# Pool does the last two softplus steps of the second direction and z's gate product; the last z block moves one unit later

## The edit

For the second direction Pool does parts 2 and 3 of softplus (dt and du), and VectorE keeps parts 0 and 1, which now come up to two units earlier. For both directions ScalarE writes tanh + 1 of z into an SBUF tile (one more Copy for each block), and Pool multiplies it into z/2, where VectorE did both in one instruction from PSUM. ScalarE's tanh of the last z block comes after the decays of unit 15 instead of after those of unit 14. Pool no longer waits for VectorE at unit 10. The diff, without the renamed semaphores:

```diff
@@ -69,10 +69,11 @@
 AT_TANH, AT_X, AT_PROJ_PE, AT_PROJ, AT_STEP_PE, AT_STEP, AT_RATIO = 2, 2, 2, 4, 3, (5, 5, 6), 7
 PE_ROWS = 2
 AT_SQUARE = (8, 10)
-AT_SOFTPLUS = ((1, 1, 2, 2), (8, 9, 10, 10), (11, 12, 13, 14))
-POOL_WAITS = (1, 2, 10)
+AT_SOFTPLUS = ((1, 1, 2, 2), (8, 8, 8, 8), (10, 11, 12, 13))
+POOL_PARTS = (2, 3)
+POOL_WAITS = (1, 2)
 IN_SBUF = 7
-AT_Z_PE, AT_Z, AT_ZS = ((1, 6, 8), (10, 11, 13)), ((3, 8, 9), (11, 12, 14)), ((3, 9, 10), (12, 13, 15))
+AT_Z_PE, AT_Z, AT_ZS = ((1, 6, 8), (10, 11, 13)), ((3, 8, 9), (11, 12, 15)), ((3, 8, 9), (14, 15, 17))
 AT_OUT_PE, AT_OUT_NEXT = 14, (17, 19)
 
 
@@ -360,7 +361,7 @@
-        s_xp, s_st, s_z, s_out = stage("xproj", "act"), stage("step", "act", "dve"), stage("z", "dve"), stage("out", "dve")
+        s_xp, s_st, s_z, s_out = stage("xproj", "act"), stage("step", "act", "dve"), stage("z", "act"), stage("out", "dve")
...
@@ -666,12 +669,12 @@
             s_z.wait_filled(sp, 2 * DC - 1)
             w2_load(EARLY_SLOTS + 1)
             w1_load(EARLY_SLOTS + 2)
-            sp.wait_ge(du_ready, 4)
+            sp.wait_ge(du2_ready, 2)
             sp.wait_ge(dA_ready, UNITS)
             sp.wait_ge(summed, AT_OUT_PE + 1)
             w2_load(EARLY_SLOTS + 2)
             w1_load(EARLY_SLOTS + 3)
-            s_z.wait_taken(sp, 2 * DC - 1)
+            sp.wait_ge(z_ready, 2 * DC)
             sp.wait_ge(times_b, ALL_UNITS - 3)
             sp.wait_ge(times_c, ALL_UNITS - 3)
             w2_load(EARLY_SLOTS + 3)
@@ -767,6 +770,22 @@
                             ident[0:NE, at:at + 16:2].unsqueeze(2).broadcast_to([NE, HALF_GROUPS, IMAGES])))
             own.wait()
             pool.nop().then_inc(const_ready, 1)
+            def gate_ready(k):
+
+                s_z.wait_taken(pool, k)
+                v = zs[k // DC][:, k % DC, :]
+                pool.tensor_tensor(v, tanh_t[:, k % DC, :], v, ALU.mult).then_inc(z_ready, 1)
+
+            def later_part(n, some, part):
+
+                t, u = dt[1][:, some], du[1][:, some]
+                if part == 2:
+                    pool.wait_ge(part_ready, n)
+                    pool.tensor_tensor(t, t, relu_t[:, some], ALU.add).then_inc(dt2_ready, 1)
+                else:
+                    pool.wait_ge(dt2_ready, n)
+                    pool.tensor_tensor(u, t, xconv[1][:, some], ALU.mult).then_inc(du2_ready, 1)
+
             for at in range(ALL_UNITS - DVE_UNITS):
                 s, c, p = unit(at)
                 if c == 0:
@@ -782,6 +801,13 @@
                     if half < n - 1:
                         ins.then_inc(pool_half, 1)
                 ins.then_inc(times_c, 1)
+                for k in range(2 * DC):
+                    if at == AT_ZS[k // DC][k % DC]:
+                        gate_ready(k)
+                for n, some in ((1, slice(0, 1)), (2, slice(1, 3))):
+                    for part in POOL_PARTS:
+                        if at == AT_SOFTPLUS[n][part]:
+                            later_part(n, some, part)
 
 
             s_out.wait_filled(pool, 0)
@@ -909,7 +935,12 @@
                 i = DC * s + c
                 s_z.wait_filled(act, i)
                 own.then(act.activation(zs[s][:, c, :], place(s_z, i), ACT.Copy, scale=0.5))
-                act.activation(place(s_z, i), place(s_z, i), ACT.Tanh, scale=0.5).then_inc(z_tanh, 1)
+                own.then(act.activation(place(s_z, i), place(s_z, i), ACT.Tanh, scale=0.5))
+                if s == 0:
+                    act.wait_ge(x_ready, DC + c + 1)
+                else:
+                    act.wait_ge(z_ready, c + 1)
+                act.activation(tanh_t[:, c, :], place(s_z, i), ACT.Copy, bias=1.0).then_inc(s_z.taken["act"], 1)
 
             def step_out(s, c):
                 i, b_c = DC * s + c, dt_b[s][:, c:c + 1]
@@ -934,7 +965,7 @@
 
             def du_out(k):
 
-                act.wait_ge(du_ready, (1, 2, 2, 3, 4, 4)[k])
+                act.wait_ge(du_ready if k < DC else du2_ready, (1, 2, 2)[k % DC])
                 act.wait_ge(times_b, max(QUADS * k, PE_ROWS))
                 act.activation(bank(DU_BANK, 128, 0, T), du[k // DC][:, k % DC, :], ACT.Copy).then_inc(du_copied, 1)
 
@@ -972,7 +1003,7 @@
 
                 s, c, p = unit(at)
                 lo = 1 - s
-                act.wait_ge(dt_ready, 2 * s + (1, 2, 2)[c])
+                act.wait_ge(dt_ready if s == 0 else dt2_ready, (1, 2, 2)[c])
                 act.wait_ge(a_neg_ready, 2)
                 if at == IN_SBUF:
                     s_cv.wait_taken(act, 2 * DC - 1)
@@ -1230,14 +1261,14 @@
                 STT(xconv[s][:, c, :], tanh_t[:, c, :], 1.0, xconv[s][:, c, :], ALU.add, ALU.mult)\
                     .then_inc(x_ready, 1)
 
-            def z_silu(s, c):
-                dve.wait_ge(z_tanh, DC * s + c + 1)
-                STT(zs[s][:, c, :], place(s_z, DC * s + c), 1.0, zs[s][:, c, :], ALU.add, ALU.mult)\
-                    .then_inc(s_z.taken["dve"], 1)
-
             def softplus_part(s, some, n, part):
 
-                if part == 0:
+                if s > 0 and part == 1:
+                    dve.wait_ge(squares_ready, 2 * n + 2)
+                    own.wait()
+                    STT(dt[s][:, some], g_t[:, some], ATANH[1][0], dt[s][:, some], ALU.add, ALU.mult)\
+                        .then_inc(part_ready, 1)
+                elif part == 0:
                     dve.wait_ge(squares_ready, 2 * n + 1)
                     own.step(STT(dt[s][:, some], dt[s][:, some], ATANH[0][0], e_t[:, some], ALU.add, ALU.mult))
                 elif part == 1:
@@ -1307,7 +1338,7 @@
                     .then_inc(scanned, 1)
 
             def gating(k):
-                s_z.wait_taken(dve, k)
+                dve.wait_ge(z_ready, k + 1)
                 dve.wait_ge(summed, QUADS * (k + 1))
                 v = zs[k // DC][:, k % DC, :]
                 TT(v, y_of(k), v, ALU.mult).then_inc(gated, 1)
@@ -1325,7 +1356,7 @@
                     x_half(1, 1)
                 for n, (s, some) in enumerate(((0, slice(1, 3)), (1, slice(0, 1)), (1, slice(1, 3)))):
                     for part in range(4):
-                        if at == AT_SOFTPLUS[n][part]:
+                        if at == AT_SOFTPLUS[n][part] and (n == 0 or part not in POOL_PARTS):
                             softplus_part(s, some, 1 + n, part)
                 if at < 2:
                     times_B(at + 1)
@@ -1337,12 +1368,8 @@
                 if at in POOL_WAITS:
                     own.wait()
                     if at > 1:
-                        dve.wait_ge(*((x_ready, 2 * DC) if at == 2 else (du_ready, 3)))
+                        dve.wait_ge(x_ready, 2 * DC)
                     dve.nop().then_inc(pool_may_go, 1)
-                for s in range(2):
-                    for c in range(DC):
-                        if at == AT_ZS[s][c]:
-                            z_silu(s, c)
                 if at >= QUADS + 1 and (at - 1) % QUADS == 0:
                     gating((at - 1) // QUADS - 1)
             for at in range(ALL_UNITS - DVE_UNITS, ALL_UNITS):
```

More of the change, by code:

```diff
@@ L395, in build_tower @@
                     if at == AT_Z_PE[s][c]:
-                        beside(s_z, "dve")
+                        beside(s_z, "act")
             if at == AT_PROJ_PE:
@@ L505, in build_tower @@
         xh_ready, offset_added = sem("xh_ready"), sem("offset_added")
-        x_tanh, x_ready, z_tanh = sem("x_tanh"), sem("x_ready"), sem("z_tanh")
+        x_tanh, x_ready = sem("x_tanh"), sem("x_ready")
         pool_may_go, pool_half = sem("pool_may_go"), sem("pool_half")
         ratio_ready, squares_ready = sem("ratio_ready"), sem("squares_ready")
+        dt2_ready, du2_ready, z_ready = sem("dt2_ready"), sem("du2_ready"), sem("z_ready")
+        part_ready = sem("part_ready")
         dt_ready, du_ready, du_copied = sem("dt_ready"), sem("du_ready"), sem("du_copied")
```

## The computation

```python
xz = jnp.einsum('bld,ed->ble', x, W_in)
xc, z = jnp.split(xz, 2, axis=-1)
xconv = jax.nn.silu(conv_b + sum(conv_w[:, k] * xp[:, k:k + L, :] for k in range(K)))
proj = jnp.einsum('bld,ed->ble', xconv, W_x)
dtr, Bt, Ct = ...
dt = jax.nn.softplus(jnp.einsum('blr,dr->bld', dtr, W_dt) + b_dt)
# scan over l:
#   h = exp(dt * A) * h + (dt * xconv) * B;  y = sum over the 16 states of h * C
y = (y + xconv * D) * jax.nn.silu(z)
return jnp.einsum('bld,ed->ble', y, W_out)
```

## The kernel as it stood

| what | before |
|---|---|
| time, median of 3 runs | 418.71 us (415.73 to 420.5) |
| profiled execution: its time, span of its slowest core | 416.51 us, 414.8 us |
| spans of the 8 cores | 406.1 to 414.8 us |
| PE busy | 321.2 us (77%) |
| DVE busy | 169.7 us (41%) |
| ACT busy | 117.2 us (28%) |
| POOL busy | 85.3 us (21%) |
| Pool's products (L781) | 24, 43.1 us, mean 1803 ns |
| VectorE's scans (L1306) | 23 listed, 40.9 us, mean 1780 ns |
| DMA | 94.79 MB, mean 229 GB/s |

### Its profile

One profiled execution on the slowest core, in us unless ns is written; L12 is line 12 of the kernel. 1 busy time (PEld: TensorE's weight loads), 2 busy tenths in 40 slices (PEclk: granted clock), 3 DMA queues, 4 the chain that ended last, 5 costly groups with the idle time before them and its releaser, 6 DMA issues.

```text
span 414.8 us, 6873 instructions; the slowest of 8 cores (406.1 to 414.8 us)
## 1 busy us (share of the span) xinstructions
PE 321.2 (77%) x2754; PEld 253.3 (61%) x2754; DVE 169.7 (41%) x370; ACT 117.2 (28%) x314; POOL 85.3 (21%) x138
## 2 busy tenths in 40 slices
PE   6979787395799888984865575447696898899997
PEld 6868676395686455643541342233592896689996
DVE  0756999959964111010000000001379556606101
ACT  1857598535403111010000000001142002335230
POOL 1911456636701000000000000001364103000000
PEclk9995969979999999998896886898896999999999
DMA  7969975999996899999999999999999200000000
GB/s 180 273 198 247 299 277 196 255 312 335 344 330 249 234 323 320 346 333 332 339 346 340 340 342 334 344 342 263 217 223 238 67 0 2 2 0 2 0 2 15
DMA packets 17579, 94.79 MB, mean 229 GB/s; under 512 B 3940, under 2 KB 5451, under 8 KB 9484
## 3 DMA queue, kind: packets, MB, share of 16 engines
q1 hardware_dynamic: 17548, 94.35, 73.6%
HBM read 94.15 MB, written 0.20 MB: 227 GB/s over the span
## 4 chain that ended last, share of the span: by engine, by line
PE 37%; DMA 18%; DVE 15%; issue 7%; SPq 6%; ACT 4%; POOL 1%; DVEq 0%; ACTq 0%
PE ps L1595 35%; DMA arena<-in_e_w 18%; SPq L602 3%; DVE arena L1306 3%; SPq L595 2%; DVE arena L1298 2%; ACT ps L990 2%; PE ps L1603 1%; PE ps L1844 1%; POOL arena L781 1%; DVE arena L577 1%; ACT arena L1041 1%; SPq L607 1%; DVE stats L1165 1%; DVE arena L1465 0%
## 5 line engine op out<-in xcount | busy, mean ns | idle before, releaser
L1595 PE MATMUL ps<-arena 128*32 128x192 f32 (+14 forms) x1936 | 195.8, 402 | 70.0 <-issue 36.0
L1595 PEld LDWEIGHTS ps<-arena 128*32 128x32 f32 (+11 forms) x1936 | 140.0, 136 | 110.6 <-issue 93.1
L1430 DVE TENSOR_TENSOR arena<-ps,arena 128x48 f32<-128x48 f32 x32 | 6.6, 208 | 136.8 <-PE ps L1844 136.1
L1595 PE MATMUL ps<-arena,ident 128*128 128x196 f32 (+2 forms) x220 | 52.0, 388 | 11.7 <-POOL arena L781 8.0
L1595 PE MATMUL ps<-ident 128*128 128x128 f32 x438 | 57.1, 284 | 1.6 <-POOL ident L732 1.6
L1595 PEld LDWEIGHTS ps<-ident 128*128 128x128 f32 x438 | 53.6, 197 | 4.8 <-issue 2.9
L1595 PEld LDWEIGHTS ps<-arena,ident 128*128 128x128 f32 (+2 forms) x220 | 42.4, 214 | 19.3 <-POOL arena L781 11.0
L781 POOL TENSOR_TENSOR arena<-arena 128x784 f32<-128x784 f32 (+1 forms) x24 | 43.1, 1803 | 48.1 <-DMA arena<-bc_rows 19.8
L1041 ACT ACTIVATE arena<-arena 128x48 f32<-128x48 f32 x32 | 7.2, 243 | 136.8 <-DVE arena L1430 136.6
L1306 DVE TENSOR_TENSOR_SCAN arena<-ps,arena 128x784 f32<-128x784 f32 x23 | 40.9, 1780 | 1.7 <-ACT ps L990 1.7
L990 ACT ACTIVATE ps<-arena 128x192 f32<-128x192 f32 x92 | 33.3, 410 | 9.9 <-DVE arena L1306 9.8
(11 more groups left out here) (207 smaller groups left out, 193.4 us busy)
## 6 DMA issues: line engine op xcount, KB each, us to landing
arena<-in_e_w SPq DMA_DIRECT2D x63, 1152.0 KB, 27.0
arena<-bc_rows SPq DMA_DIRECT2D x8, 784.0 KB, 9.3
arena<-in_mlp_w SPq DMA_DIRECT2D x10, 576.0 KB, 13.7
arena<-in_e_w SPq DMA_DIRECT2D x2, 576.0 KB, 38.1
arena<-in_patches SPq DMA_DIRECT2D x2, 294.0 KB, 5.5
arena<-in_tok_w SPq DMA_DIRECT2D x2, 288.0 KB, 4.2
arena<-in_fwd_w_in SPq DMA_DIRECT2D x1, 576.0 KB
arena<-in_bwd_w_in SPq DMA_DIRECT2D x1, 576.0 KB
```

The source lines that it names most:

```text
L1595: return pe.matmul(dst, lhsT, rhs, start=start, stop=stop)
```

## Timing with the edit

Change in run time: -1.1%.

The changed kernel took 412.67 us, median of 4 runs (411.31 to 415.17), against 418.77 us (415.73 to 420.5) for the kernel before on the same chip: a ratio of 0.9886, 95% interval 0.9845 to 0.9926, or 4.8 us less (3.1 to 6.5). On another chip, with more runs of both, the same two kernels gave 0.9918 (0.9886 to 0.995), or 3.4 us less (2.1 to 4.8). The prediction was 2.8 us less, with 415.9 us as the time and a range that began at 412.5 us: the median lies 0.2 us inside it.

What follows compares the result with a forecast made beforehand. It took the scan stage, ending near 117 us with VectorE nearly always busy up to a 4.39 us stall, as what counts: 3.9 + 0.3 - 1.4 = 2.8 us earlier, so 418.7 - 2.8 = 415.9 us, between 412.5 and 419.5.

Steps and rivals of the forecast that it cites:

- The wait for TensorE goes, and du made by Pool becomes what the copy waits for: 3.9 us: Scan stage, unit 15: Pool's du ends near 86.1 us, VectorE could resume 0.4 us later, some 3.9 us earlier than before.
- Steps off VectorE help by about 0.3 us behind the stall: Scan stage behind VectorE's stall: of the steps VectorE loses, only the last z product counts, about 0.3 us gained.
- Two softplus steps back to back on VectorE cost 1.4 us, through a later fetch of the C rows and a later du: Unit 8: the second step waits out a Pool unit, up to 1.8 us, and may delay fetching C and du by 1.4 us.
- A gain below 5.4 us, the time for which the transfer engines stood empty at the hand-over, moves the rest: Hand-over to the experts: weight-transfer queue empty for 27% of 20 us, 5.4 us; a smaller gain shifts everything behind it.
- Softplus on Pool: Units 12 and 13: Pool makes dt and du, about 1.0 us per 392-column step, with du ending near 86.1 us.

## Afterwards

### Why the prediction was right, and which of its terms were off

The main cause is one wait between two engines. Before, ScalarE had to do the tanh of the last block of z ahead of two things that VectorE needed: the decays of unit 15, and the copy of du (the scan's input, dt times xconv) for the next channel block. TensorE delivered that z block late, and VectorE stood still for it, 2.1 to 4.4 us on the eight cores. With the tanh moved one unit later, and VectorE's product of that block with it, this stall was 0.4 us on every core. The way from the first scan to the hand-over to the experts shrank from 101.50 to 97.87 us (means of the cores), and the time fell by 3.4 us (ratio 0.9918, 0.9885 to 0.995). The whole change gave 97.66 us and 4.8 us, or 98.18 us and 3.4 us on another chip. With TensorE's block a unit earlier instead, in the kernel before, it was 97.98 us and 4.3 us. With Pool's work kept and only the tanh put back, the way was 100.49 us: 1.0 us of 3.8 was left.

The forecast was 2.8 us less and most likely a change within 1%, in a range of 412.5 to 419.5 us. The median of 412.67 us is inside it by 0.2 us only. The ratio on the first chip is 1.1% faster, which had been given a chance of 0.25; on the second it is 0.8%. So the direction and the mechanism came out, and the size was put too low.

- *The wait for TensorE goes, and du made by Pool becomes what the copy waits for: 3.9 us.* The step was right, its size was not. In the trace after, ScalarE's copy of du was released by Pool's du step and began at 86.81 us, and the z block's tanh came behind it at 87.42 us. The forecast was 86.1 us for du and 86.5 us for VectorE; it resumed at 87.18 us on the slowest core. Pool's 392-column steps took 1.01 us each, as estimated, and its products 1.85 us instead of the 2.00 us read off a row in which VectorE's step had delayed one; but Pool began unit 12 at 81.19 us instead of 80.09 us. The term was 2.9 us on the mean (7.01 to 4.07 us between the 15th and the 16th scan). Of the missing 1.0 us one half is that the forecast read only the slowest core, where that distance was 7.52 us. The other half is that the distance left over was 4.07 us and not 3.6 us, since du came later.
- *Steps off VectorE help by about 0.3 us behind the stall.* The price was right: without the z product the seven units behind the 16th scan took 18.48 us on every core with the tanh put back, and 18.74 us before. In the changed kernel it was 18.62 us on the mean, as on three cores VectorE waited there for TensorE. The forecast left out a second gain: 0.37 us between the last scans and the layer norm (8.00 to 7.63 us), in every kernel with the z products on Pool and in none without. Why that is was not tested.
- *Two softplus steps back to back on VectorE cost 1.4 us, through a later fetch of the C rows and a later du.* This is the term that failed in the sum, though its first links are there. The second step did take 1.82 us behind Pool's product (forecast: up to 1.8 us), the scan of unit 9 came 1.9 us later, the fetch was issued 1.2 us later (37.38 us after the first scan instead of 36.16 us) and Pool began unit 12 1.0 us later. But VectorE did not lose the time for good: at unit 11 it was behind by 0.3 us only, as the delay stood in place of a wait for ScalarE's decays, and up to the 15th scan the way was 50.14 us against 50.53 us before, no longer. What was left of the cost was a later du, and that is already in the 2.9 us above. With the step a unit later in the changed kernel it took 0.34 us, Pool began unit 12 0.7 us earlier and the way was 0.7 us shorter, half of the 1.4 us and close to the 0.5 us between two profiles of one kernel. The time was 1.3 to 2.7 us lower with overlapping intervals, so the exact price stays open.
- *A gain below 5.4 us, the time for which the transfer engines stood empty at the hand-over, moves the rest.* The direction held in all runs: the five kernels with a way shorter by 3.3 to 4.5 us took 2.7 to 6.1 us less. The idle time between 110 and 137 us fell from 5.5 to 0.4 us on the mean, more than the way. Part of it had only moved: between 60 and 80 us it rose from 4.4 to 6.3 us (4.9 us in the second profile of the change). With the step a unit later the two were 1.6 and 4.2 us, although the way was shorter still. So the way alone does not set the gap, and a gap of 0.4 us does not show that a shorter scan stage would pay less; what else sets it was not tested.
- *Softplus on Pool.* The forecast counted it as what du then waits for, and as no gain. The traces show none either: with the steps back on VectorE and all else of the change kept, the 16th scan followed the 15th 0.5 us sooner, the units behind took 0.6 us more, and the way was 97.37 us. The times leave it open: that kernel gained 2.7 us (ratio 0.9936, 0.9905 to 0.9967), the change 3.4 and 4.8 us. With Pool's work but without the move the time was still 2.2 us below the kernel before (0.2 to 0.9%), where the traces account for 1.0 us, 0.6 us of it from the z products on Pool. Whether Pool's work brings more than that stays open.

The way shrank by 3.84 us where 2.8 us were forecast. The stall gave 1.0 us less than its term, the stretch ahead of it cost nothing and came out 0.4 us shorter where 1.4 us were set against the gain, and 0.4 us came behind the last scans. That the sum came out near is in part luck, as errors of both signs met in it.

### What to carry to other kernels

A stall of one engine is often the order of work on a second: look at what stands ahead of the awaited instruction in that engine's queue, and at what *that* waits for. Here the z tanh was needed much later than the decays behind it, so it could move, or its input could be made earlier; either took the stall to 0.4 us. What the work moved between engines added is 0.6 us where the traces can tell it, without the move and from the z products; with the move in place the ways with and without it (97.66 and 98.18 against 97.87 us) are not told apart. The move itself was not free: the units behind took 0.6 us more, as the moved work then stood ahead of later decays, while making the input earlier cost nothing there (18.74 us in both). A wait counted as a cost must be checked against the wait that follows it: if the next instruction waits for another engine anyway, most of it is free. Read the stall on all cores before sizing it, as the slowest core may show more than the mean. And profile one kernel twice before reading a few tenths of a us out of such means: here they differed by 0.5 us.

### What the runs showed of the hardware

A VectorE instruction with both inputs in SBUF did not run beside Pool's product in these traces; the later of the two waited. On the slowest core of the changed kernel the 128x196 step issued at 65.01 us took 1.82 us, to 66.83 us, while Pool's third product ended at 66.61 us (61.02 + 5.59); begun while Pool stood idle, in the kernel with the step a unit later, it took 0.34 us. Behind Pool it took 1.81 or 1.82 us on all eight cores. Where VectorE's step came first, Pool's product took 2.09 us instead of 1.85 us:

```profile
75.49 0.54 DVE L1269 SCALAR_TENSOR_TENSOR arena<-arena 128x392 f32<-128x392 f32 x1
...
75.65 2.09 POOL L800 TENSOR_TENSOR arena<-arena 128x784 f32<-128x784 f32 x1 [1.24 <-DVE arena L1337]
```

Scans and products with an input in PSUM ran beside Pool at their usual 1.78 and 0.95 us. The Trainium skill, page "GPSIMD Engine Reference", section "Key points", states that Pool "Shares its SBUF interfaces with VectorE", with contention for VectorE instructions that have two SBUF inputs. The trace agrees with it: the steps that waited have two, the scans and products that did not have one.

How late TensorE's z block came, and so how long VectorE stood still, went with TensorE's granted clock. Rows of TensorE in the kernel before, on the slowest core and on core 7:

```profile
83.08 0.99 PE L1595 MATMUL ps<-arena 128*128 128x196 f32 x2 [3.67 <-DVE arena L1313]
83.86 2.82 PE L1595 MATMUL ps<-arena,ident 128*128 128x196 f32 x8
86.48 1.51 PE L1595 MATMUL ps<-arena 96*128 96x196 f32 x4
...
82.29 0.57 PE L1595 MATMUL ps<-arena 128*128 128x196 f32 x2 [3.67 <-DVE arena L1313]
82.70 1.49 PE L1595 MATMUL ps<-arena,ident 128*128 128x196 f32 x8
84.03 0.83 PE L1595 MATMUL ps<-arena 96*128 96x196 f32 x4
```

And the windows from 84 to 86 us of the same two cores; the third number from the end is the clock:

```profile
84.00:86.00 2.00, 2.00 (x8) 2.00 (x7) 1.97 (x2) 0.00 (x0) 0.09 (x1) 0.50 1.03 293
...
84.00:86.00 2.00, 2.00 (x14) 2.00 (x13) 1.18 (x2) 1.07 (x4) 0.00 (x0) 1.00 1.00 232
```

The same work, from the end of the wait to the end of the z block (the last of the three rows), took 4.91 us at 0.50 (1.2 GHz) and 2.57 us at 1.00 (2.4 GHz), and VectorE stood still for 4.39 and 2.06 us. On all eight cores the stall was 0.5 us shorter than this stretch. So on five of the cores 2.3 us of the stall were the low clock.

What made the clock fall these traces do not settle. On the slowest core before, it read 1.00 up to 80 us and 0.50 from 82 us on, behind a wait of 3.67 us; on core 7 it stayed at 1.00 behind a wait of the same length. In the changed kernel the block took 1.51 us on three cores, where before it had on six. The change took VectorE out of this chain whatever the clock: with the move alone, TensorE's block took 1.51 us on all eight cores and VectorE still waited for 0.4 us only.
